# Gated attention and expert block: VectorE instead of ScalarE and GpSimd forms the output tiles

**Trace summary.** How to read it: one execution, slowest core, us unless ns; L and a number is a source line. 1 busy time by engine, 2 the same in 40 slices (tenths; PEclk the granted TensorE clock), 3 DMA queues, 4 the chain that set the end, 5 groups by cost and what they waited for, 6 DMA issues and landing times.

```text
span 383.4 us, 6331 instructions
## 1 busy us (share of the span) xinstructions
PE 366.4 (96%) x2164; PEld 347.8 (91%) x2164; DVE 256.2 (67%) x701; ACT 169.2 (44%) x283; POOL 189.9 (50%) x119
## 2 busy tenths in 40 slices
PE   7998969399999999999999999999999999999996
PEld 7766849399999999999899999999899999998996
DVE  1388979987688865876778765876778765463701
ACT  1376775044563347243573346342582342043030
POOL 0065999638641795037640785137740682032511
PEclk9999989699999999999999999999999999999999
DMA  6999930032913155040822246031831310001102
GB/s 212 390 402 385 386 123 2 0 139 65 293 55 104 63 166 217 0 147 24 287 89 68 96 121 262 0 109 55 274 109 55 109 55 2 0 3 55 56 0 109
DMA packets 16703, 48.76 MB, mean 127 GB/s; under 512 B 2096, under 2 KB 6320, under 8 KB 16688
## 3 DMA queue, kind: packets, MB, share of 16 engines
q1 hardware_dynamic: 16272, 48.31, 35.4%
q10 hardware_dynamic: 416, 0.26, 0.3%
HBM read 40.18 MB, written 8.39 MB: 127 GB/s over the span
## 4 chain that ended last, share of the span: by engine, by line
PE 88%; DVE 6%; ACT 2%; DMA 2%; issue 0%; POOL 0%; SPq 0%; DVEq 0%
PE bank L1075 61%; PE bank L1085 9%; PE bank L1191 6%; PE bank L1161 3%; PE bank L1122 3%; PE bank L1105 3%; DMA xd_first<-in_x_cols 2%; DVE xd_lo L797 1%; PE bank L1131 1%; PE bank L1115 1%; DVE combine L930 1%; DVE diff L924 1%; PE bank L1201 1%; ACT xd_hi L579 1%; DVE diff L920 1%
## 5 line engine op out<-in xcount | busy, mean ns | idle before, releaser
L1075 PE MATMUL bank<-w_ext_hi,xt_hi 128*128 128x384 f32 (+1 forms) x384 | 132.4, 345 | 4.3 <-DVE row_sums L816 3.6
L1075 PE MATMUL bank<-w_ext_lo,xt_hi 128*128 128x384 f32 (+1 forms) x384 | 129.8, 338 | 0.0
L1075 PE MATMUL bank<-w_ext_hi,xt_lo 128*128 128x384 f32 (+1 forms) x384 | 129.7, 338 | 0.0
L1075 PEld LDWEIGHTS bank<-w_ext_hi,xt_hi 128*128 128x128 f32 x384 | 73.0, 190 | 5.9 <-DVE row_sums L816 4.5
L1075 PEld LDWEIGHTS bank<-w_ext_hi,xt_lo 128*128 128x128 f32 x384 | 72.7, 189 | 0.2
L1075 PEld LDWEIGHTS bank<-w_ext_lo,xt_hi 128*128 128x128 f32 x384 | 72.5, 189 | 0.0
L499 POOL TENSOR_TENSOR fin<-fin,resid 128x1024 f32<-128x1024 f32 x15 | 35.9, 2395 | 20.8 <-ACT fin L639 20.8
L639 ACT ACTIVATE fin<-bank,fin_shift,fin_scale 128x384 f32<-128x384 f32 (+1 forms) x45 | 25.2, 629 | 33.4 <-PE bank L1191 33.4
L476 POOL TENSOR_TENSOR cd_lo<-cd_raw,cd_hi 128x1024 fp32r<-128x1024 f32 x12 | 29.4, 2473 | 20.7 <-ACT cd_hi L583 20.7
L493 POOL TENSOR_TENSOR resid<-x,tf_bias 128x1024 f32<-128x1024 f32 x16 | 39.0, 2457 | 0.5
L613 ACT ACTIVATE y<-x,x_neg_mean 128x1024 f32<-128x1024 f32 x16 | 18.5, 1153 | 41.2 <-DVE x_var L893 41.1
(11 more groups left out here) (136 smaller groups left out, 719.8 us busy)
## 6 DMA issues: line engine op xcount, KB each, us to landing
out<-fin SPq DMA_DIRECT2D x15, 512.0 KB, 2.6
cd_raw<-in_ctx_cols SPq DMA_DIRECT2D x14, 512.0 KB, 6.7
xd_raw<-in_x_cols SPq DMA_DIRECT2D x14, 512.0 KB, 7.6
cs_raw<-in_ctx SPq DMA_DIRECT2D x14, 512.0 KB, 4.5
x_w<-in_x SPq DMA_DIRECT2D x14, 512.0 KB, 3.3
w_ext_raw<-in_w_ext_t SPq DMA_DIRECT2D x4, 768.0 KB, 14.6
w_ext_raw<-in_w_ext_t SPq DMA_DIRECT2D x2, 784.0 KB, 11.6
cd_first<-in_ctx_cols SPq DMA_DIRECT2D x2, 512.0 KB, 6.6
```

What stands on the lines that cost most here:

```text
L1075: last = nc.tensor.matmul(dst, w_at(weights[a], k), m_at(moving[c], k), start=(k == 0 and (a, c) == PARTS[0]), stop=(k == steps - 1 and (a ...
```

**Timings so far.**

- median of 3 runs: 386.69 us (385.5 to 386.98)
- profiled execution, its own time: 385.24 us
- its span in the trace: 383.4 us
- TensorE busy: 366.4 us, 96%
- VectorE busy: 256.2 us, 67%
- ScalarE busy: 169.2 us, 44%
- GpSimd busy: 189.9 us, 50%
- chain that ended last: TensorE: 88%
- chain that ended last: VectorE: 6%

**Computes.**

```
x1  = x + tanh(g_xattn) * attention(layernorm(x), ctx)
out = x1 + tanh(g_ffn) * ffn(layernorm(x1))
ffn(n) = n @ W_base.T + b_base + lora(n)     # 8 experts, top 2 by a router, rank 16
attention(q, ctx): channel mixes of q and ctx, a scalar per group, group norm, + ctx
```

**Modification.** The three PSUM banks of a tile are read by VectorE, one scalar_tensor_tensor for each bank, which multiplies by the row's scale and adds `resid`. ScalarE adds the row's shift to both tiles of `resid` in place ahead of that. GpSimd's additions into `fin` are gone. `added` takes the place of `banks_read` as the semaphore that frees PSUM banks. In VectorE's order the first tile stands behind `hct_low(i - 1, 1)`, ahead of the statistics of batch i+1; the second stands at the end of the step. Only the very last tile was already formed this way.

```diff
-            def add(b, t):
-                pool.wait_ge(resid_ready, count(T, b, t + 1))
-                pool.wait_ge(banks_read, banks_read_by(b, t))
-                nc.gpsimd.tensor_tensor(fin[:, :], fin[:, :], resid[:, t, :], ALU.add).then_inc(added, 1)
...
-            def finish(b, t):
...
-                for (lo, hi), src in zip(CHUNKS, banks):
-                    last = nc.scalar.activation(fin[:, max(lo - BASE, 0):hi - BASE], src, ACT.Identity,
-                                                bias=fin_shift[:, t:t + 1], scale=fin_scale[:, t:t + 1])
-                last.then_inc(banks_read, 1)
...
+            def shift(b):
+
                 act.wait_ge(fin_scalars_ready, count(1, b, 1))
+                for t in range(T):
+                    act.wait_ge(resid_ready, count(T, b, t + 1))
+                    nc.scalar.activation(resid[:, t, :], resid[:, t, :], ACT.Identity, bias=fin_shift[:, t:t + 1])\
+                        .then_inc(shifted, 1)
...
                 hct_high(i - 1, 0)
+                shift(i - 1)
                 x1_center(i, 0)
-                finish(i - 1, 0)
                 x1_center(i, 1)
...
+            def finish(b, t):
+                dve.wait_ge(shifted, count(T, b, t + 1))
+                dve.wait_ge(stored, credited(16 * T, b, 16 * t))
+                dve.wait_ge(ffn_done, count(T, b, t + 1))
+                for n, (lo, hi) in enumerate(CHUNKS):
+                    at = slice(max(lo - BASE, 0), hi - BASE)
+                    src = first_bank[t][:, BASE:hi] if n == 0 else rest_bank[t][n - 1][:, 0:hi - lo]
+                    last = nc.vector.scalar_tensor_tensor(fin[:, at], src, fin_scale[:, t:t + 1], resid[:, t, at],
+                                                          ALU.mult, ALU.add)
+                last.then_inc(added, 1)
...
                 new_residual(i)
                 hct_low(i - 1, 1)
+                finish(i - 1, 0)
                 if prepare:
                     for t in range(T):
                         x_stat(i + 1, t)
...
                     x_shifts(i + 1)
                     sum_inputs(i + 1, 1)
+                finish(i - 1, 1)
...
                 pe.wait_ge(c_lo_ready, split_count(T, i, T))
-                pe.wait_ge(banks_read, banks_read_by(i - 2, 1))
+                pe.wait_ge(added, added_by(i - 2, 1))
                 y_chunk(i, 0)
```

More of the change, by code:

```diff
@@ L265, in gated_block_kernel @@
         ffn_done = sem("ffn_done")
-        banks_read = sem("banks_read")
         added = sem("added")
@@ L271, in gated_block_kernel @@
         tail_done = sem("tail_done")
-        tail_shifted = sem("tail_shifted")
+        shifted = sem("shifted")
         tail_added = sem("tail_added")
@@ L303, in credited, with added_by @@
             return 1 + count(per_batch, b, k)
-        def banks_read_by(b, t):
+        def added_by(b, t):
             return CREDIT + T * b + t + 1
@@ L397, in store @@
             def store(b, t):
-                sp.wait_ge(added, credited(T, b, t + 1))
+                sp.wait_ge(added, added_by(b, t))
                 sp.dma_start(out_v[b][:, t, :], fin[:, :]).then_inc(stored, 16)
@@ L489, in residual @@
             def residual(b):
-                pool.wait_ge(added, credited(T, b, 0))
+                pool.wait_ge(added, added_by(b - 1, T - 1))
                 for t in range(T):
@@ L539, in step @@
                 rstd_x1(i)
-                add(i - 1, 0)
                 if prepare:
@@ L544, in step @@
                     ctx_low(i + 1, 1)
-                add(i - 1, 1)
             step(1, True)
@@ L551, in _ @@
             residual(NB - 1)
-            add(NB - 1, 0)
         @block.scalar
@@ L654, in half_high @@
                     .then_inc(chunk_hi, 1)
-            act.sem_inc(banks_read, CREDIT)
-            for free in (hct_lo_ready, added, stored):
+            act.sem_inc(added, CREDIT)
+            for free in (hct_lo_ready, stored):
                 act.sem_inc(free, 1)
@@ L729, in ends @@
                         ctx_column(i + 1, t)
-                    finish(i - 1, 1)
             def step(i, prepare):
@@ L755, in _ @@
             xt_high(NB - 1, 1)
-            finish(NB - 2, 1)
             xt_high(NB - 1, 2)
@@ L761, in _ @@
             hct_high(NB - 1, 0)
-            finish(NB - 1, 0)
+            shift(NB - 1)
             hct_high(NB - 1, 1)
-            shift_last()
         @block.vector
@@ L904, in fin_scalars @@
                 dve.wait_ge(x1_rstd_ready, count(1, b, 1))
-                dve.wait_ge(banks_read, banks_read_by(b - 1, T - 1))
+                dve.wait_ge(added, added_by(b - 1, T - 1))
                 nc.vector.tensor_scalar(fin_scale[:, :], x1_rstd[:, :], tg[:, 1:2], None, ALU.mult)
@@ L1059, in _ @@
             hct_low(NB - 1, 1)
-            dve.wait_ge(tail_shifted, 1)
+            finish(NB - 1, 0)
+            dve.wait_ge(shifted, T * NB)
             dve.wait_ge(stored, credited(16 * T, NB - 1, 16 * (T - 1)))
@@ L1155, in transposes @@
                     elif q > 0 and xt_bank(b, q) not in tr_bank:
-                        pe.wait_ge(banks_read, banks_read_by(b - 1, 0))
+                        pe.wait_ge(added, added_by(b - 1, 0))
                     elif q > 0:
@@ L1170, in first_chunk @@
                 pe.wait_ge(xt_lo_ready, count(NQ, b, 2 * t + 2))
-                pe.wait_ge(banks_read, banks_read_by(b - 1, t))
+                pe.wait_ge(added, added_by(b - 1, t))
                 ffn_chunk(b, t, first_bank[t][:, 0:WIDTH[0]], 0).then_inc(first_done, 1)
@@ L1293, in step_end @@
                 if prepare:
-                    pe.wait_ge(banks_read, banks_read_by(i - 1, 0))
+                    pe.wait_ge(added, added_by(i - 1, 0))
                     for t in range(T):
```

**Effect.** New time over old: 1.0139, so slower.

The changed kernel takes 391.39 us (median of 4, 391.11 to 391.75) against 386.1 us before (median of 4, 385.15 to 386.98): ratio 1.0139, 95% interval 1.0119 to 1.0159. It is slower by 5.3 us, in the range that was given.

A forecast was written before the change was run, and what follows sets the result against it. TensorE was taken to bound the loop (busy 96% of the span, 88% of the chain). Loop 3.7 us plus tail 0.5 us gave 4.2, taken as 3.8: 390.5 us, slower by 1%, range 387.2 to 392.5.

The forecast's parts named there:

- the work taken off ScalarE and GpSimd gives nothing back: Whole loop: the work removed from these two engines lies beside TensorE's chain, so removing it gains nothing.
- The price of one tile: VectorE's three output instructions for one tile, read from the last tile in the tail: 1.01 + 0.62 = 1.63 us.
- The slack of 1.02 us: Loop: GpSimd's second low part of the context ends at 224.52, TensorE needs it before its products at 225.54.
- the overrun: Loop: the first tile's 1.63 us shift exceeds the 1.02 us slack by 0.6 us in six steps, 3.7 us.
- the second tile hardly adds: Loop: the second tile's output on VectorE ends near 225.3, so it hardly adds to TensorE's wait.
- The tail, 0.5 us: Tail: second tile of the last batch but one ends near 350.98, ahead of xt_lo at 350.45: 0.5 us more.
- The way to the other side: Loop: x_shift runs before GpSimd starts, some 2 us return, only the tail's 0.5 remains: 387.2 us; within 0.5%, chance 0.20.
- The sum: Whole kernel: loop 3.7 us and tail 0.5 us make 4.2 us, taken as 3.8 because instructions overlap at their ends.

**Why the prediction was right, and where a term was too small.**

**The cause.** The first tile's output was put into the one stretch of VectorE's order that stands ahead of TensorE's next products with little to spare. There it delays the statistics of the next batch by 1.44 us, with them the sum that GpSimd's second low part of the context needs, and TensorE waits for that low part in each of six loop steps: the step grew from 43.63 to 44.40 us. With these three VectorE instructions moved one place forward, ahead of the second tile's `hct_low`, into 2.20 us in which VectorE stood idle for ScalarE, the kernel took 386.56 us instead of 391.39, and the step was 43.62 us. With the first tile left to ScalarE and GpSimd it took 386.33 us. The kernel before took 385.86 us beside these two, and 386.1 beside the changed kernel.

**That the work taken off ScalarE and GpSimd gives nothing back: right.** The forecast said that it lies beside TensorE's chain. GpSimd went from 189.9 to 154.2 us of busy time, ScalarE from 169.2 to 160.5, and with both costs on VectorE taken off the chain the kernel took 385.66 us, ratio 1.0001 (0.9988 to 1.0013). The relief was worth nothing that could be measured.

**The price of one tile, 1.63 us: a little too high.** It was summed from two durations of the last tile. In the loop the three instructions span 1.52 us, and what stands behind them starts 1.44 us later, because ends overlap.

**The slack of 1.02 us: too large; this is the term that was mis-sized.** It is the time by which GpSimd's second low part could come later before TensorE's products at the head of a step would wait. It was read from the end of GpSimd's low part (224.52) to the start that the chain of waits gives to TensorE's products (225.54). That start is the end of the piece before it in the chain. The timeline has the first product start at 225.30, while the transposes still drain, and in the changed kernel a product started 0.13 us after the low part ended. So the slack was 225.30 - 224.52 - 0.13 = 0.65 us, and the overrun 1.44 - 0.65 = 0.79 us; the traces show 0.77. The forecast had 0.6 (3.7 us in all), and it came that near by luck as well: the price was 0.19 us too high and the slack 0.37 us too large, so half of the second error was made up by the first. The first step's overrun cannot be read cleanly in the profiled execution, since a stretch at a lower clock lies just ahead of it.

**That the second tile hardly adds: right.** In the changed kernel its three instructions ran from 227.06 to 228.58, and TensorE started at 229.78. With the second tile alone on VectorE the step was 43.63 us: PSUM banks freed later than ScalarE had freed them cost nothing.

**The tail, 0.5 us: right.** There the output of the second tile of the last batch but one stood ahead of the first `xt_lo` of the last batch, a low part that TensorE was waiting for. With that output moved behind the first two `xt_lo`, TensorE's products of the last batch started 0.47 us sooner, counted from the head of the last step.

**The way to the other side: it did not come.** The forecast left open that a one-column `x_shift`, 2.35 us long, might run before GpSimd begins its first low part and give the time back. It moved along with everything around it: 2.36 us after the change, again beside GpSimd's first low part. There it stands between the statistics and the sum `x_w`, on the way that TensorE now waits for; no run took it out.

**The sum.** 4.2 us were added up and 3.8 were taken for the overlaps; from the first of the six waits to the last, five steps, the trace has 221.91 us where it had 218.24, 3.67 more. Six overruns are then about 4.4 us by estimate, with the tail 4.9, and 5.3 lie between the medians. The last 0.4 us are not explained; the executions of the kernel before spread over 1.8 us. Of the 6.4 us between the two profiled spans another 1.3 are a stretch of the changed kernel's execution in which TensorE's clock was granted 0.74 of 2.4 GHz, where the profiled execution of before had 1.00. Over whole executions the mean granted clock lay in the same band, 0.982 to 0.987 after the change and 0.981 to 0.990 in 25 executions before, so this stretch is not counted to the change. A kernel with the first tile alone on VectorE was not tried.

**What to carry to other kernels.**

Work that moves to an engine off the critical path is priced by its place in that engine's order, not by the engine's busy share: VectorE was at 67%, and 1.5 us in one place cost 0.77 us a step here while the same 1.5 us one instruction earlier cost the loop nothing. Look for the idle time that the timeline shows in brackets and put the new work ahead of it, if its inputs are there. Read slack to the start of the waiting instruction in its engine's timeline, not to the piece of the chain, and take off it the time from the end of the releasing instruction to such a start (0.13 us here).

**What the runs showed of the hardware.**

VectorE's hold-ups beside GpSimd hang on where the operands lie. In the kernel after, the one-column `x_shift` with operands in SBUF took 0.15 us in one place and 2.36 us in the other, where it began 0.06 us after GpSimd's first low part, and ended with it. GpSimd's one-column power (`x_rstd`) shows the reverse, 0.55 us in one place and 1.54 in the other:

```profile
220.38 0.55 POOL L464 TENSOR_TENSOR x_rstd<-x_var,minus_half 128x1 f32<-128x1 f32 x1 [4.86 <-DVE x_var L756]
222.01 1.54 POOL L464 TENSOR_TENSOR x_rstd<-x_var,minus_half 128x1 f32<-128x1 f32 x1 [1.08 <-DVE x_var L756]
223.52 2.40 POOL L470 TENSOR_TENSOR cs_lo<-cs_raw,cs_hi 128x1024 fp32r<-128x1024 f32 x1
```

The first power stood beside VectorE's statistics, the second beside its sum of two SBUF operands (221.85 to 223.13). The output's three instructions, with one operand in PSUM, took 1.52 us both with GpSimd idle (217.15) and beside its second low part (227.06, GpSimd at work from 227.28). The Trainium skill, "SBUF — State Buffer", section "SBUF: two separate sides", says that VectorE instructions with two SBUF inputs and GpSimd instructions that read SBUF take a shared pair of ports in turn, each for its whole length; these rows agree, and they agree that an operand in PSUM avoids it.
